# Order of rests and statistics on VectorE, and the slot of the power on POOL, in a pipelined 30-step feed-forward loop

**Profile.** How to read it: one execution, slowest core, us unless ns; L and a number is a source line. 1 busy time by engine, 2 the same in 40 slices (tenths; PEclk the granted TensorE clock), 3 DMA queues, 4 the chain that set the end, 5 groups by cost and what they waited for, 6 DMA issues and landing times.

```text
span 4719.8 us, 107029 instructions
## 1 busy us (share of the span) xinstructions
PE 4465.0 (95%) x36300; PEld 4290.0 (91%) x36300; DVE 4478.8 (95%) x9464; ACT 3625.4 (77%) x5378; POOL 3690.2 (78%) x2704
## 2 busy tenths in 40 slices
PE   7898996999999988999999979999999799999998
PEld 6787786999999988999999979999999799999998
DVE  7999997999999999999999999999999999999999
ACT  5777775888888866888888858888888588888886
POOL 4676675888888867888888858888888588888886
PEclk8999997999999999999999989999999899999999
DMA  1222223000000001000000020000000100000001
GB/s 60 68 69 70 68 69 107 0 0 0 0 0 0 0 22 49 0 0 0 0 0 0 0 71 0 0 0 0 0 0 0 36 0 0 0 0 0 0 0 36
DMA packets 87702, 85.51 MB, mean 18 GB/s; under 512 B 4720, under 2 KB 87536, under 8 KB 87664
## 3 DMA queue, kind: packets, MB, share of 16 engines
q1 hardware_dynamic: 87664, 85.08, 5.6%
HBM read 51.51 MB, written 33.55 MB: 18 GB/s over the span
## 4 chain that ended last, share of the span: by engine, by line
PE 81%; DVE 11%; issue 7%; DVEq 0%; DMA 0%; ACT 0%; POOL 0%; SPq 0%; ACTq 0%; POOLq 0%
PE ps L488 56%; PE ps L506 20%; PE ps L519 3%; DVE x_sb L678 3%; DVE nmx L703 1%; DVE x_st L739 1%; PE ps L435 1%; DVE g_st L748 1%; DVE hn L723 1%; DVE state L813 1%; DVE mxl L698 1%; DVE x_sb L841 0%; DVE neg L731 0%; DVE st L803 0%; DVE state L784 0%
## 5 line engine op out<-in xcount | busy, mean ns | idle before, releaser
L379 POOL TENSOR_TENSOR state<-state,th 128x1024 f32<-128x1024 f32 x960 | 2308.5, 2405 | 417.4 <-ACT th L613 417.4
L488 PE MATMUL ps<-w_hi,g_hi 128*128 128x256 f32 x7680 | 2234.8, 291 | 1.5 <-DVE g_lo L793 1.5
L488 PE MATMUL ps<-w_lo,g_hi 128*128 128x256 f32 x7680 | 2149.6, 280 | 0.0
L488 PE MATMUL ps<-w_hi,g_lo 128*128 128x256 f32 x7680 | 2146.5, 279 | 0.0
L813 DVE SCALAR_TENSOR_TENSOR state<-ps,rstd,c_bc 128x256 f32<-128x256 f32 x3840 | 1592.4, 477 | 186.0 <-PE ps L488 158.6
L593 ACT ACTIVATE g_hi<-ps 128x1024 fp32r<-128x1024 f32 x960 | 988.1, 1029 | 838.4 <-PE ps L506 838.4
L488 PEld LDWEIGHTS ps<-w_lo,g_hi 128*128 128x128 f32 x7680 | 1460.8, 190 | 0.0
L488 PEld LDWEIGHTS ps<-w_hi,g_hi 128*128 128x128 f32 x7680 | 1457.3, 190 | 1.9 <-DVE g_lo L793 1.9
L488 PEld LDWEIGHTS ps<-w_hi,g_lo 128*128 128x128 f32 x7680 | 1457.1, 190 | 0.0
L803 DVE BATCH_NORM_STATS2 st<-state 128x6 f32<-128x512 f32 x1920 | 1270.2, 703 | 0.0
L506 PE MATMUL ps<-ident,state 128*128 128x128 f32 x7680 | 1032.3, 278 | 150.3 <-issue 78.5
(11 more groups left out here) (81 smaller groups left out, 2979.4 us busy)
## 6 DMA issues: line engine op xcount, KB each, us to landing
xin<-in_x SPq DMA_DIRECT2D x64, 256.0 KB, 2.7
xres<-in_x SPq DMA_DIRECT2D x64, 256.0 KB, 2.6
x_scratch<-xres SPq DMA_DIRECT2D x64, 256.0 KB, 2.2
x_sb<-x_scratch SPq DMA_DIRECT2D x32, 512.0 KB, 8.7
out<-x_sb SPq DMA_DIRECT2D x32, 512.0 KB, 2.9
gw<-in_L_gnn_W SPq DMA_DIRECT2D x1, 256.0 KB, 2.8
a_bc<-in_L_gnn_a SPq DMA_DIRECT2D x1, 256.0 KB, 4.2
adj_i<-in_adj SPq DMA_DIRECT2D x1, 256.0 KB, 4.4
```

The source lines that it names most:

```text
L379: nc.gpsimd.tensor_tensor(state[:, u], state[:, u], th[:, j % TR], ALU.add).then_inc(f_u, 1)
L488: last = nc.tensor.matmul(ps[:, q + t // 2, t % 2 * C:(t % 2 + 1) * C], g[:, r, t, c], w[:, c], start=(n == 0), stop=(n == len(parts) - 1))
```

**Starting point.**

| | before |
|---|---|
| median of 3 runs | 4726.58 us (4723.55 to 4727.21) |
| profiled execution, its own time / span | 4721.57 us / 4719.8 us |
| mean granted TensorE clock | 0.974 |
| PE busy (all; 2900 to 3250 us) | 4465.0 us, 95%; 346.69 of 350 us, clock 1.00 |
| DVE busy (the same) | 4478.8 us, 95%; 333.23 of 350 us |
| ACT busy (the same) | 3625.4 us, 77%; 283.81 of 350 us |
| POOL busy (the same) | 3690.2 us, 78%; 294.30 of 350 us |
| sum on POOL, L379 | x960, mean 2405 ns |
| add and power on POOL, L368 and L372 | x480 each, mean 207 and 1647 ns |
| statistics on DVE, L803 | x1920 (two a unit), mean 703 ns |
| rest on DVE, L793 | x960, mean 941 ns |
| next state on DVE, L813 | x3840 (four a unit), mean 477 ns |

**Computes.**

```python
def step(h, _):
    h = h + 0.01 * jnp.tanh(h)
    h = h * jax.nn.sigmoid(h)
    h = _layernorm(h, ln_w, ln_b)
    h = jnp.einsum('bsc,dc->bsd', h, W) + b
    return (h, None)

x = x + _L0_gnn_ref(_layernorm(x, axis=-1), adj, L0_gnn_W, L0_gnn_a)
x = x + _L0_ffn_ref(_layernorm(x, axis=-1), L0_ffn_ln_w, L0_ffn_ln_b, L0_ffn_W, L0_ffn_b)
```

**Change tried.** Inside the loop VectorE's statistics of unit u + 3 and rest of unit u + 2 change places; what they compute stays. On POOL the add and the power of a pair move from the slot of lag 3, where they stood ahead of that slot's sum, to the slot of lag 4: one more sum now stands ahead of them.

```diff
             def slot(k, j, live):
-                if live(3) and (j - 3) % 2 == 1:
-                    n, u = k * UNITS + j - 3, (j - 3) % UNITS
+                if live(4) and (j - 4) % 2 == 1:
+                    n, u = k * UNITS + j - 4, (j - 4) % UNITS
                     pair = slice(u - 1, u + 1)
                     pool.wait_ge(f_bn, n + 1)
...
                 if live(0):
...
                     pool.wait_ge(f_t, k * UNITS + j + 1)
                     nc.gpsimd.tensor_tensor(state[:, u], state[:, u], th[:, j % TR], ALU.add).then_inc(f_u, 1)
-            scan_slots(pool, SLOTS, UNITS, (0, 3), slot)
+            scan_slots(pool, SLOTS, UNITS, (0, 4), slot)
...
+                        if not (isinstance(k, int) and k * UNITS + u + 2 >= SLOTS):
+                            rest(k * UNITS, u + 2)
                         if not (isinstance(k, int) and k * UNITS + u + 3 >= SLOTS):
                             stats(k * UNITS, u + 3)
-                        if not (isinstance(k, int) and k * UNITS + u + 2 >= SLOTS):
-                            rest(k * UNITS, u + 2)
```

**Forecast.** TensorE's slot of 3.81 us was taken to bound the steady loop; 0.12 us x about 936 units, 112 us, gave 4615 us, and some 5 us for misses made it 4620 us, range 4592 to 4672 us.

**Outcome.** Run time went down by 3.0%.

| | before | after |
|---|---|---|
| median of 4 runs | 4726.88 us (4723.55 to 4727.21) | 4584.37 us (4581.57 to 4586.13) |
| ratio | | 0.970, 95% interval 0.9683 to 0.9716 |
| span of the profiled execution | 4719.8 us | 4579.8 us |
| one slot of the steady loop | 3.943 us | 3.830 us |
| 8 units of the first batch border, first to last output sum | 57.2 us | 52.7 us |

The changed kernel is 142.5 us faster.

A forecast was written before the change was run, and what follows sets the result against it.

The forecast's parts named there:

- The wait: Steady loop: TensorE waits about 0.25 us for VectorE's rest before every second group of transposes, 10.9 us in 350 us.
- The size of the loop's gain: Steady loop: with the wait gone, 0.12 us for each of about 936 units, 112 us in all.
- The batch borders: Units at a batch border: left out of the about 936 units counted, so no gain was put on them.
- set aside for misses: Rest to transposes in the steady loop: some 5 us left in case the narrow fit is missed.
- TensorE sets the pace: Steady loop after the change: TensorE's undisturbed slot of 3.81 us is the limit, above VectorE's 3.77 us.
- the power's loop fits by 0.1 to 0.2 us: Steady loop: POOL's later power delays VectorE about 1.2 us, yet its rest ends 0.1 to 0.2 us before the transposes.
- The way to a slower kernel: Loop through POOL's power, about 15.2 us over four slots, comes out 0.7 us longer: 3.97 us each, about 4765 us; slower 0.09.

**Why the forecast had the cause right and the size too small.**

**Main cause.** In the steady loop TensorE's transposes waited for VectorE's rest (PSUM minus the high half), which stood last in VectorE's slot, behind the statistics. With the whole change, which puts the rest first, that wait fell from 10.9 us in a window of 350 us to 0.5 us, and a slot from 3.943 to 3.830 us. With VectorE's order alone changed, and POOL as before, the kernel took 4574.6 us against 4724.1 us (ratio 0.9678, 0.9662 to 0.9694): this part alone gives a gain of the size of the whole. With POOL's later power alone it took 4855.0 us (ratio 1.0274).

**The wait: right. The size of the loop's gain: close, in part by luck.** The forecast read from the trace that the unnamed "issue" wait ahead of the transposes ended with the rest, and put the gain at 0.12 us a slot, 112 us. Measured were 0.113 us a slot. With the border operations of both kernels reading PSUM, which makes the borders equally long, the difference was 111.9 us. But 0.113 us is the difference of two terms that the forecast had otherwise: VectorE's new order alone took 0.150 us from a slot, and the later power gave 0.037 us back.

**The batch borders: the step that failed.** The forecast counted its gain only over the 936 units that aren't at a batch border, put the three borders at nothing, and gave no reason. They gave 25 to 30 us, the greater part of the 36 us between 4620 us and the measured time; 5 us more is what the forecast set aside for misses. At a border VectorE runs, for each unit, an output sum (the scaled state plus the loaded input, both in SBUF) and four scalings of the next batch's input from SBUF to SBUF. When one of these starts while POOL's tanh sum runs, it is held: it ends only after that sum. Before, the eight output sums of the first border took 2186 ns on average, and after 1280 ns, which makes 7.2 us, while the scalings stayed as they were (648 and 658 ns). In the kernel before, POOL ran one sum right behind the power and the next as soon as its tanh was there, so one met the output sum and one the scaling:

```profile
1768.73 2.88 DVE L841 SCALAR_TENSOR_TENSOR x_sb<-state,x_sb 128x1024 f32<-128x1024 f32 x1
1771.64 3.28 DVE L784 TENSOR_SCALAR state<-x_sb,x_mv,x_rstd 128x256 f32<-128x256 f32 x4
```

```profile
1768.11 2.41 POOL L379 TENSOR_TENSOR state<-state,th 128x1024 f32<-128x1024 f32 x1
1771.33 2.47 POOL L379 TENSOR_TENSOR state<-state,th 128x1024 f32<-128x1024 f32 x1 [0.81 <-ACT th L613]
```

In the changed kernel the first of the two falls on VectorE's statistics and next state, which took no longer for it, and only the second meets a scaling:

```profile
1728.66 2.39 POOL L379 TENSOR_TENSOR state<-state,th 128x1024 f32<-128x1024 f32 x1 [2.87 <-ACT th L613]
1733.29 2.46 POOL L379 TENSOR_TENSOR state<-state,th 128x1024 f32<-128x1024 f32 x1 [2.24 <-ACT th L613]
```

```profile
1728.67 1.30 DVE L803 BATCH_NORM_STATS2 st<-state 128x6 f32<-128x512 f32 x2
1729.89 1.64 DVE L813 SCALAR_TENSOR_TENSOR state<-ps,rstd,c_bc 128x256 f32<-128x256 f32 x4
1731.56 1.23 DVE L841 SCALAR_TENSOR_TENSOR x_sb<-state,x_sb 128x1024 f32<-128x1024 f32 x1
1732.82 3.40 DVE L784 TENSOR_SCALAR state<-x_sb,x_mv,x_rstd 128x256 f32<-128x256 f32 x4
```

A pair of border units takes 14.66 us (1715.23 to 1729.89) instead of 16.4 to 16.8 us. This comes from POOL's part of the change: with VectorE's order alone the pair still took 16.57 us, and with the later power alone the eight output sums of the first border spanned 47.6 us instead of 57.2 us. That it is the hold, and not the order of sums and transposes, was shown by letting both operations read PSUM: the pair then took 13.7 us in either kernel. The Trainium skill, SBUF — State Buffer, section Who interferes with whom, says that a VectorE instruction contends with GpSimd when it has two SBUF inputs and the GpSimd instruction reads SBUF, or when it runs in a mode with both ports, and that whoever starts later waits for the other's whole instruction. The runs agree: an output sum cut to four columns took 0.16 us alone and 2.08 us under POOL's sum, and ended 0.03 us after it. The scaling, with one tensor from SBUF besides its two scalars per partition, was held too; in which mode it ran, no trace shows.

**TensorE sets the pace, and the power's loop fits by 0.1 to 0.2 us: wrong in both halves, and the errors nearly cancelled.** TensorE's own slot is 3.79 us, seen where only VectorE's order was changed, not the 3.81 us taken from one pair of slots. The loop of transposes, tanh, sum, power, next state, rest and transposes doesn't fit under it: four slots took 15.32 us, against 15.2 us forecast for the loop and 15.17 us for TensorE. In one slot of the changed kernel the rest ends at 3007.94 us and the transposes' weight load starts at 3008.01, with the next state kept waiting by the power before it. So the later power costs 0.037 us a slot, about 35 us over the kernel, and gives back about 28 us at the borders (28.6 us each in the changed kernel, 38.0 us with VectorE's order alone).

**The way to a slower kernel** that the forecast named was that this loop comes out 0.7 us longer over four slots. It came out about 0.1 us longer. That the loop is real is shown by the later power without VectorE's new order: it adds the statistics to the loop, four slots took 16.5 us, and the kernel lost 128 us to 131 us (4855.0 us against 4724.1 to 4726.9 us).

**What to carry to other kernels.**

When two engines hand a buffer back and forth, put first in each engine's slot the operation whose end releases the busiest engine, and the one that only feeds a slow side chain last; the wait to look for may be called "issue", so compare its end with the ends of the other engines' instructions. A change that moves a POOL operation should be priced in every phase of the kernel, also where VectorE only does its rare work: look there for VectorE instructions of one shape whose shortest and median durations differ, and for the POOL instruction that ends with them. And test the two parts of a change singly: here VectorE's order alone gave at least the whole gain, and the later power took from the loop about what it gave at the borders.

**What the runs showed of the hardware that was not expected.**

- The hold of VectorE behind POOL doesn't shrink with VectorE's work: an output sum of 128x4 elements took 161 ns at the shortest and 2087 ns at the longest in one kernel, one of 128x1024 elements 1224 and 3147 ns.
- Moving one input to PSUM ends the hold: with one input from PSUM and one from SBUF, the output sum of 128x1024 elements took 1223 to 1226 ns at all six borders of the two kernels, also where it started under POOL's sum. The scaling of 128x256 elements, from SBUF up to 2499 ns in the kernel before, took at most 547 ns from PSUM. It pays for that: a mean of 537 ns from PSUM, against a median of 405 ns from SBUF.
- Two POOL sums back to back can hold VectorE through both. With VectorE's order alone, four scalings took 5.30 us where the undisturbed four take 1.38 us. No single scaling was held through both sums: at this border the longest took 2.43 us, and here the first two of the four were held, one by each sum.
